# Attention layers on each query's 64 nearest keys, in quarters of 64x64, with a new order and new banks

### What is the reference?

```python
x = x + _L1_ffn_ref(_layernorm(x, axis=-1), ...)
...
for i in range(DEPTH):                      # 6; 16 heads of 64, WINDOW 32
    x = attn_layer(shift_tokens(x), Wqkv[i], q_scale[i], k_scale[i], Wo[i]) + x
    x = ffn_layer(shift_tokens(x), ln_g[i], ln_b[i], W1[i], b1[i], W2[i], b2[i]) + x
...
# attn_layer: q and k are normalised per head, scaled and rotated; then local_attention:
bk2, bv2 = (look(bk), look(bv))             # block before and own block: 64 keys per 32 queries
mask = (it < jb) | (it > jb + w) | (jb == -1)
sim = jnp.einsum('bhwie,bhwje->bhwij', bq, bk2) * QK_SCALE
attn = jax.nn.softmax(jnp.where(mask, -max, sim), -1)
out = jnp.einsum('bhwij,bhwje->bhwie', attn, bv2)
...
return out @ Wo
```

### Which lines change?

- Scores, exponentials and probabilities keep 64 keys per query (two blocks of 32) instead of 128, so eight heads fit a bank; two banks per batch hold them, and batches alternate between banks 4, 5 and 6, 7.
- Two heads' probabilities are transposed together. The transposed rows of the keys lie in another order, so each product is made in quarters of 64x64, and values in three arrangements are needed; four DMAs per batch (`stack_values`) make the two that the projection doesn't. Value columns and output weights are permuted before the launch to match.
- The output projection and the residual run per batch, and the shift for the FFN moves from VectorE to GpSimd. The orders of all engines and the loads of weights on the DMA queue are rewritten to go with it; the FFN uses other banks.

The diff, cut to its core (of TensorE's new order only the new lines are shown; the orders of the other engines are cut):

```diff
-HIDDEN_BANKS = ((5, 4), (0, 1), (2, 3))
+KW = 2 * WINDOW
+MEAN_BANK, VAR_BANK, OUT_BANK = 7, 6, 6
+GATE_BANKS, VALUE_BANKS = (5, 4, 5), (4, 5, 4)
...
-    band = np.where((i[None, :] <= i[:, None]) & (i[None, :] >= i[:, None] - WINDOW), 0.0, -MASKED)
+    own, row_, key = i[:, None] // WINDOW, i[:, None] % WINDOW, np.arange(WINDOW)[None, :]
+    before, same = np.where(key >= row_, 0.0, -MASKED), np.where(key <= row_, 0.0, -MASKED)
+    band = np.where(own == 0, np.concatenate([same, np.full((P, WINDOW), -MASKED)], 1), np.concatenate([before, same], 1))
...
+            def stack_values(n, buf):
+                sp.wait_ge(sem("v_ready"), 2 * n + 2)
+                h = P // 2
+                src, dst = d_v[buf].rearrange("p (e x) -> p e x", e=2), d_vs[buf]
+                for to, of in ((dst[h:P, 0, :], src[0:h, 1, :]), (dst[0:h, 0, :], src[h:P, 0, :]),
+                               (dst[0:h, 1, :], src[WINDOW:WINDOW + h, 0, :]), (dst[h:P, 1, :], src[WINDOW:WINDOW + h, 1, :])):
+                    sp.dma_start(to, of).then_inc(sem(f"vs_loaded{buf}"), 16)
...
-            def scale_probs(u, c):
-                pool.wait_ge(sem("rsum"), 4 * u + c + 1)
-                r = rsum[:, c, :].unsqueeze(2).broadcast_to([P, 4, S])
-                pool.tensor_tensor(probs[:, c], probs[:, c], r, ALU.mult).then_inc(sem("p_scaled"), 1)
+            def scale_probs(u, r):
+                pool.wait_ge(sem("rsum"), 2 * u + r + 1)
+                by = rsum8[:, r, :].unsqueeze(2).broadcast_to([P, DH // 2, KW])
+                pool.tensor_tensor(d_p[:, r], d_p[:, r], by, ALU.mult).then_inc(sem("p_scaled"), 1)
...
+            def ffn_shift(n, b, slot, before=None):
+                pool.wait_ge(sem("y1"), n + 1)
+                if before is not None:
+                    pool.wait_ge(*before)
+                h = D // 2
+                pool.tensor_copy(d_xf[0:h, slot, :], flat(y)[0:h, bass.ds(b * S, S)]).then_inc(sem("xf_ready"), 1)
+                pool.wait_ge(sem("xf_ready"), 2 * n + 1)
+                pool.tensor_copy(d_xf[h:D, slot, 1:S], flat(y)[h:D, bass.ds(b * S, S - 1)]).then_inc(sem("xf_ready"), 1)
...
+            def exps(u, par, r, ps, bk_):
+                if ps[0] == 0:
+                    act.wait_ge(sem("nb"), 2 * u + r + 1)
+                for p in ps:
+                    e = act.activation(d_p[:, r, p, :], bank[bk_][:, p * KW:(p + 1) * KW], ACT.Exp,
+                                       bias=nb8[:, r, p:p + 1], scale=d_rq[par][:, 2 * p + r:2 * p + r + 1],
+                                       accum_out=sums8[:, r, p:p + 1])
+                if ps[-1] == DH // 2 - 1:
+                    e.then_inc(sem("p"), 1)
...
+            def maxima(u, par, r, bk_):
+                dve.wait_ge(sem("s_ps"), 2 * u + r + 1)
+                dve.reduce_max(mx8[:, r, :], bank3(bk_, DH // 2), AX.X).then_inc(sem("mx"), 1)
+                dve.wait_ge(sem("mx"), 2 * u + r + 1)
+                dve.wait_ge(sem("rq"), u + 1)
+                dve.scalar_tensor_tensor(nb8[:, r, :], mx8[:, r, :], -1.0, of_parity(d_rq[par][:, :], r),
+                                         ALU.mult, ALU.mult).then_inc(sem("nb"), 1)
...
+            def residual(n, b, bk_):
+                dve.wait_ge(sem("wo_ps"), n + 1)
+                yb = cut(y, b * S, S)
+                dve.tensor_tensor(yb, bank[bk_][:, 0:S], yb, ALU.add).then_inc(sem("y1"), 1)
...
+            def scores(u, mine):
+                pe.wait_ge(sem("qkt_act"), 2 * u + 2)
+                pe.wait_ge(sem("qkt_dve"), 2 * u + 2)
                 for r in range(2):
+                    mm(f32v(mine + r), ident16[:, :], band16[:, :].unsqueeze(1).broadcast_to([P, DH // 2, KW]),
                        start=True, stop=False)
+                for half in range(2):
+                    for i in range(4):
+                        for w in range(S // WINDOW):
+                            q = slice(w * WINDOW, (w + 1) * WINDOW)
+                            k0 = max(w - 1, 0) * WINDOW
+                            o = (4 * half + i) * KW
+                            for r in range(2):
+                                rows_ = slice(DD * r, DD * (r + 1))
+                                m = mm(bank[mine + r][q, o:o + q.stop - k0], d_qkt[rows_, half, i, q],
+                                       d_qkt[rows_, 2 + half, i, k0:q.stop], start=False, stop=(half == 1 and i == 3))
+                                if half == 1 and i == 3 and w == S // WINDOW - 1:
+                                    m.then_inc(sem("s_ps"), 1)
...
+            def probs_transposed(u, r, mine):
+                pe.wait_ge(sem("p_scaled"), 2 * u + r + 1)
                 for i in range(4):
+                    m = transpose(bank[mine + r][:, i * S:(i + 1) * S], flat(d_p[:, r])[:, i * P:(i + 1) * P])
+                m.then_inc(sem("pt_ps"), 1)
...
-            def attend(u, t, buf):
-                pe.wait_ge(sem("pt_act" if t else "pt_dve"), 2 * u + 2)
-                pe.wait_ge(sem("v_ready"), 2 * u + t + 1)
+            def attend_ready(u, r, buf, loads):
+                pe.wait_ge(sem(f"vs_loaded{buf}"), 64 * loads)
+                pe.wait_ge(sem("pt_act" if r else "pt_dve"), u + 1)
+            def attend(u, r, buf, mine):
+                h = P // 2
+                v = d_v[buf].rearrange("p (e x) -> p e x", e=2)
                 for i in range(4):
-                    for r in range(2):
-                        o = t * N + (2 * i + r) * DD
-                        m = mm(bank[(4, 6)[t]][r * DD:(r + 1) * DD, i * S:(i + 1) * S], d_v[buf][:, o:o + DD],
-                               probs_t[:, 2 * t + r, i, :])
+                    cols = slice((4 * r + i) * DD, (4 * r + i + 1) * DD)
+                    for q0, q1 in ((0, 64), (64, 96), (96, 128)):
+                        for e in range(2):
+                            rows_ = slice(e * h, (e + 1) * h)
+                            if q0 == 64:
+                                value = d_vs[buf][rows_, 1, cols]
+                            elif (q0 == 0) == (e == 0):
+                                value = v[rows_, e, cols]
+                            else:
+                                value = d_vs[buf][rows_, 0, cols]
+                            m = mm(bank[mine + r][rows_, i * S + q0:i * S + q1], value, d_pt[rows_, r, i, q0:q1])
                 m.then_inc(sem("ot_ps"), 1)
-            def ffn_wo(hl, u, half):
-                pe.wait_ge(sem("wo_loaded"), 16 * ((hl - 1) // NG + 1))
-                pe.wait_ge(sem("ot"), 2 * u - 1 + half)
-                for p in range(4 * half, 4 * half + 4):
-                    m = mm(f32v(3), d_wo[:, p, :], d_ot[:, p, :], start=(p == 0), stop=(p == NP - 1))
-                if half:
-                    m.then_inc(sem("wo_ps"), 1)
+            def out_projected(n, loads, bk_):
+                pe.wait_ge(sem("wo_loaded"), 16 * loads)
+                pe.wait_ge(sem("ot"), 2 * n + 2)
+                for p in range(NP):
+                    m = mm(bank[bk_][:, 0:S], d_wo[:, p, :], d_ot[:, p // 4, p % 4, :], start=(p == 0), stop=(p == NP - 1))
+                m.then_inc(sem("wo_ps"), 1)
...
             def half_layer(hl, first=False, last=False):
                 for j in range(G):
                     u, par = G * hl + j, j % 2
+                    mine, other = 4 + 2 * par, 6 - 2 * par
                     tail = not (first and j == 0)
                     more = not (last and j == G - 1)
+                    ahead = not (last and j >= 2)
+                    layer = hl // NG if j < 2 else (hl + 1) // NG
+                    if not (last and j == G - 1):
+                        pe.wait_ge(sem("v_ready"), 2 * u + 4)
+                    else:
+                        pe.wait_ge(sem("y_updated"), hl)
+                        pe.wait_ge(sem("y1"), u - 1)
+                    if j == 1 and not first:
+                        pe.wait_ge(sem("ln_step"), 3 * (LN_F + hl - 1) + 2)
+                    if j == 2 and not first:
+                        pe.wait_ge(sem("gated"), FC * hl)
+                    scores(u, mine)
                     if tail:
+                        attend_ready(u - 1, 1, (j - 1) % G, hl + (j > 0))
+                    if more:
+                        transposed(u + 1, (0,))
                     if tail:
+                        attend(u - 1, 1, (j - 1) % G, other)
                     if j == 2 and not first:
                         ffn_w2(hl)
+                    if more:
+                        transposed(u + 1, (1,))
+                    if tail:
+                        if j == 2 and not first:
+                            pe.wait_ge(sem("y_updated"), hl)
+                        out_projected(u - 1, (hl if j else hl - 1) // NG + 1, other)
+                    if ahead:
+                        project_v(u + 2, par, layer, (other + 1, other))
+                    probs_transposed(u, 0, mine)
                     if j == 0 and not first:
```

(176 more changed lines are left out.)

361 lines of the change are left out of this document (108 added, 253 removed).

### What does the profiler show before the change?

How to read it: one execution, slowest core, us unless ns; L and a number is a source line. 1 busy time by engine, 2 the same in 40 slices (tenths; PEclk the granted TensorE clock), 3 DMA queues, 4 the chain that set the end, 5 groups by cost and what they waited for, 6 DMA issues and landing times.

```text
span 1452.6 us, 34428 instructions
## 1 busy us (share of the span) xinstructions
PE 1260.0 (87%) x12362; PEld 783.0 (54%) x12362; DVE 1058.4 (73%) x2164; ACT 881.6 (61%) x2720; POOL 717.0 (49%) x743
## 2 busy tenths in 40 slices
PE   5997999599767799888889898888988988899975
PEld 3884676457534455555555555545555555555542
DVE  5664434446868888787988878798888878798862
ACT  4662112133436777687777768677776768777771
POOL 6777700400026665556564655566555555656440
PEclk8886999899979999999999999999999999999997
DMA  4221201013300000010000200001000200000000
GB/s 143 59 55 52 74 29 58 0 65 130 124 0 2 2 2 2 3 55 21 1 3 1 74 2 1 3 7 69 1 2 2 74 3 1 3 1 30 1 2 14
DMA packets 25734, 42.62 MB, mean 29 GB/s; under 512 B 3686, under 2 KB 18028, under 8 KB 24828
## 3 DMA queue, kind: packets, MB, share of 16 engines
q1 hardware_dynamic: 21468, 32.05, 6.3%
q0 software_dynamic: 4128, 8.46, 2.2%
HBM read 31.58 MB, written 0.52 MB: 22 GB/s over the span
## 4 chain that ended last, share of the span: by engine, by line
PE 44%; DVE 26%; issue 11%; ACT 11%; POOL 6%; DVEq 1%; DMA 0%; POOLq 0%; SPq 0%; ACTq 0%
PE bank L1222 38%; ACT ar L666 7%; PE bank L1225 7%; DVE ar L1027 4%; DVE ar L1030 4%; DVE mx L1062 3%; POOL ar L433 2%; DVE d_ss L1037 2%; POOL ar L439 2%; DVE ar L1114 2%; POOL ar L448 2%; DVE ar L1070 1%; DVE nb L1065 1%; ACT ar L637 1%; ACT ar L493 1%
## 5 line engine op out<-in xcount | busy, mean ns | idle before, releaser
L1222 PE MATMUL bank<-ar 64*32 64x64 f32 (+7 forms) x9208 | 539.7, 257 | 36.4 <-issue 11.1
L1222 PEld LDWEIGHTS bank<-ar 64*32 64x32 f32 (+2 forms) x9208 | 365.8, 127 | 205.2 <-issue 165.8
L666 ACT ACTIVATE ar<-bank,nb,d_rq 128x128 f32<-128x128 f32 x768 | 341.8, 464 | 121.4 <-DVE nb L1065 121.2
L1225 PE MATMUL bank<-con,ar 128*128 128x128 f32 x1832 | 272.9, 293 | 94.3 <-POOL ar L433 34.1
L433 POOL TENSOR_TENSOR ar<-ar,rsum 128x512 f32<-128x512 f32 x192 | 197.3, 1039 | 308.8 <-DVE rsum L1085 308.8
L1225 PEld LDWEIGHTS bank<-con,ar 128*128 128x128 f32 x1832 | 219.7, 150 | 174.3 <-issue 60.4
L493 ACT ACTIVATE ar<-bank 128x512 f32<-128x512 f32 (+1 forms) x426 | 244.8, 607 | 98.2 <-PE bank L1222 57.2
L1222 PE MATMUL bank<-ar,d_xs 128*128 (+1 forms) x576 | 271.2, 608 | 4.3 <-issue 4.2
L439 POOL TENSOR_TENSOR ar<-ar 128x512 f32<-128x512 f32 x192 | 238.5, 1276 | 26.0 <-DVE ar L1030 25.9
L666 ACT ACTIVATION_READ_ACCUMULATOR ar<-bank,nb,d_rq 128x1 f32 x768 | 161.7, 211 | 0.0
L1222 PEld LDWEIGHTS bank<-ar,d_xs 128*128 128x128 f32 x576 | 103.3, 193 | 105.3 <-issue 104.5
(11 more groups left out here) (173 smaller groups left out, 1153.2 us busy)
## 6 DMA issues: line engine op xcount, KB each, us to landing
ar<-w_qkv SPq DMA_DIRECT2D x6, 1536.0 KB, 7.3
ar<-ar SPq DMA_DIRECT2D x16, 512.0 KB, 2.9
ar<-e_w SPq DMA_DIRECT2D x16, 256.0 KB, 3.1
ar<-w_o SPq DMA_DIRECT2D x6, 512.0 KB, 3.8
ar<-rpe,idx POOLq DMA_INDIRECT x128
ar<-w SPq DMA_DIRECT2D x6, 341.0 KB
ar<-w SPq DMA_DIRECT2D x6, 128.0 KB
xt<-x_t SPq DMA_DIRECT2D x1, 512.0 KB, 3.7
```

The source lines that it names most:

```text
L666: e = act.activation(probs[:, c, i, :], bank[4 + c][:, i * S:(i + 1) * S], ACT.Exp, bias=nb[:, c, i:i + 1], scale=rq[:, c // 2, i, c % 2:c ...
L1222: return pe.matmul(dst, lhs_t, rhs, start=start, stop=stop, **kw)
L1225: return pe.transpose(dst, src, ident[0:src.shape[0], 0:src.shape[0]])
```

### How fast was the old version?

| | us | share of the span |
|---|---|---|
| time, median of 3 | 1455.23 | |
| profiled execution's own span | 1452.6 | |
| PE busy | 1260.0 | 87% |
| DVE busy | 1058.4 | 73% |
| ACT busy | 881.6 | 61% |
| POOL busy | 717.0 | 49% |
| chain that ended last: PE | | 44% |
| chain: DVE | | 26% |
| chain: ACT, issue | | 11% each |
| mean granted TensorE clock | 0.943 | |

### What did the forecast say?

The prediction took TensorE, 89% busy in the attention layers, to set the pace: -0.75 us of work and about -0.85 us of waiting per unit, -1.6 us by 48 units, -77 us, so 1378 us, range 1315 to 1450.

### Faster or slower?

New time over old: 1.0896, so slower.

The changed kernel takes 1586.86 us (median of four, 1581.09 to 1591.18) against 1454.71 us for the kernel before: ratio 1.0896, 95% interval 1.0854 to 1.0938, so it is slower by 132 us. The profiled execution's span is 1580.9 us.

The account below looks back on a forecast made before the run.

Parts of the forecast that it names:

- TensorE's waits were expected to shrink: Attention units: alternating bank pairs for scores and probabilities cut TensorE's 2.2 us of waiting per unit by about 0.85 us.
- the stretch the forecast was made from: Six attention layers from about 450 us on: 48 batch units of 20.5 us, TensorE busy 89%, VectorE 85%.
- the sum: Per attention unit: TensorE's work net -0.75 us and its waiting about -0.85 us give -1.6 us, by 48 units -77 us.
- TensorE's own work: Per attention unit: transposes and mask matmuls save 1.15 and 0.6 us, attention adds 0.6, output projection 0.4; net -0.75 us.
- the 0.03 forecast: Attention on TensorE: 96 narrower passes at 0.03 us, two quarters side by side, replace 32 at 0.071; +0.6 us per unit.
- The rival that the quarters don't overlap: Attention: 96 passes at 0.071 us cost 6.8 us, not 2.3; kernel ends near 1600 us; slower by over 1%: 0.12.
- the stacking of values stays hidden: DMA queue: the stacking of values has two units to land and should stay hidden.
- The relief of the other engines: Per unit VectorE gives up 3.2 us, GpSimd 1.5 us, ScalarE half of every exponential's columns; none on the path by itself.

### Why was the prediction wrong?

The forecast was 1378 us, 77 us faster; the kernel took 1587 us, 132 us slower. **The main cause of the slowdown is that TensorE stands still for the FFN's layer norm.** With the norm left out the changed kernel takes 1464.2 us and the kernel before 1431.7 us: the norm costs 123 us in the one and 21 us in the other, so 100 of the 132 us come with it, part of them as half clock behind the waits. In each half-layer (four units, one per batch) TensorE waits 2.87 us for the norm's input, 1.22 us for its squares and 3.46 us for the last reading of its variance. Before, it waited 0.51 us for the squares and not at all for the other two.

**TensorE's waits were expected to shrink by 0.85 us per batch unit, from 2.2 us, since scores and probabilities get alternating banks. This step failed.** They doubled, from 8.6 to 16.8 us per half-layer, or from 2.1 to 4.2 us per unit. The forecast looked at the attention's own waits, and those did shrink: TensorE's waits for GpSimd's scaling of probabilities and keys fell from 5.1 to 0.6 us per half-layer. It took the new banks for pure gain and put the side chain at nothing. The pairs 4, 5 and 6, 7 are shared with the norm: its mean and variance moved to banks 7 and 6, which the next unit's scores need, and the shift that feeds it moved to GpSimd, behind 2.04 us of key scaling. From the residual to the place that needs the norm's last reading TensorE's order had 16.7 us before and has 12.1 us now, for a chain of 17.4 and 19.6 us, and TensorE holds everything else meanwhile. That the order alone costs time was shown by putting the shift ahead of the key scaling: 1560.2 us, 27 us sooner (23 us against the kernel before beside it), with nothing removed. That the shared banks are what makes TensorE wait 3.46 us at the next scores is read from the program and the trace; no run moved the banks alone. The wait for the FFN's gate grew too, from 0.7 to 2.7 us per half-layer; what that costs was not tested.

**The clock was taken as given.** It stood at 1.00 in the stretch the forecast was made from. After, the granted clock falls to 0.5 (1.2 GHz) for 16.0 us of each half-layer, against 2.4 us before. It falls after the stops at the loop's branch and after two of the norm's waits. Work that hadn't changed got dearer: four projection passes 3.49 instead of 1.88 us behind the norm's first wait. The Trainium skill ("TensorE: Matmul & The Clock Gate", section "HAM oscillation — how this bites in real kernels") describes a kernel in which each burst of matmuls starts at the lower clock after a wait for a DMA. The trace agrees for the waits of 2.87 and 3.46 us, which are for other engines: half clock began behind each of them in all ten half-layers of the loop, and behind the 1.22 us in none.

**The loop's branch was not in the sum at all.** TensorE stops there for 2.25 and 2.12 us where the kernel before stops for 0.59 and 1.05, and the half clock follows. With the loop written out straight the changed kernel took 1546.0 us, 41 us less. The Trainium skill ("Runtime: NRT & Kernel Launch", section "Instruction fetch mechanics") says that a taken branch to a target outside the fetched window must fetch it before execution goes on; the run agrees as far as that the stops went with the branch. Why they are longer in the changed kernel is open. Its loop body has 1134 matmul instructions in place of 870, but the count alone does not explain the first stop: with the attention in wide passes the body has 878, and that stop still took 2.2 to 2.8 us, while the second fell to 0.8 to 1.1 us.

**TensorE's own work was expected to fall by 0.75 us per unit.** This was right in direction and near in size: with busy time at half clock counted half, an estimate, the work falls from 73.2 to 71.4 us per half-layer, 0.5 us per unit. The attention's 48 passes of half a unit take 1.59 us at full clock, 0.033 us each, against the 0.03 forecast, and the 16 passes of the output projection 2.02 us against 2.3. Busy time still rose, 73.7 to 78.7 us in one half-layer, because part of it now ran at half clock. The rival that the quarters don't overlap, with 0.071 us a pass and 1600 us, met the measured time by luck, not by its reason. With the attention in wide passes and the value DMAs all but removed the kernel took 1543.1 us, 44 us less, where that rival wanted 4.5 us for each of 48 units. That the stacking of values stays hidden agrees with the trace, in which no wait of TensorE from 550 to 1500 us is put down to a DMA.

**The relief of the other engines was forecast nearly right and did not shorten the kernel.** VectorE gave up 127 us (forecast 3.2 us by 48, 154 us) and GpSimd 64 us (72 us). But the chain of waits now runs through single steps in a fixed order, not through anyone's total: GpSimd doubled its share of it, from 6 to 12%, while its busy time fell.

With both the norm and the branch gone the changed kernel took 1414.1 us, 18 us under the kernel before without its norm. That allows the new attention a small gain of its own. But the yardstick kept its branch, so it isn't shown that the attention is faster by that much.

### What carries over to other kernels?

Before counting what a change frees, list who borrows the banks and the engine slots that it takes: a side chain (here a layer norm with two TensorE steps) that had slack loses it when its banks become the next unit's. For an engine with a fixed order, cost each new wait by the instruction that stands next, not by the engine's busy share, and add the half clock that can follow it. A small step late in another engine's queue is worth moving first: two copies of 0.3 us, put ahead of 2 us of scaling, gave back 23 to 27 us.

### What did the runs show of the hardware?

- In the changed kernel's loop half clock began behind every wait of 2.87 and 3.46 us and behind the branch's stops at every return, and never behind the waits of 1.22 and 1.75 us. Four projection passes behind a wait of 2.87 us took 1.6 us more for it (3.49 against 1.88 us). With the shift put first, half clock did begin behind the wait of 1.2 us in six of ten half-layers, so the length of a wait alone does not decide it.
- TensorE's loop branch costs two stops, not one. In the changed kernel one of 2.1 to 2.5 us stands before the first instruction of the body and one of 1.6 to 2.1 us after its first 30. With wide attention passes the second came after 126 and took 0.8 to 1.1 us; in the kernel before it came after 11 and took 1.0 to 1.6 us.
- A VectorE step of 128x32 (L1108) took 1.07 us where GpSimd's 1.04 us scaling of probabilities ran beside it; its shortest took 0.19 us. In the kernel before the same step always took 0.19 us, and its neighbour took 0.87 us in the median. GpSimd's key scaling waits for the result of this step, and the FFN's shift stands behind that, so the slow step delays the norm too; the chain gives it 2.2% of the stretch from 895 to 945 us.
